# Tokens placed beside the router, two experts to a region, and ScalarE's share of the feed-forward

### Which function is being tuned?

```python
x = x + cross_attention_0(layernorm(x), ctx, mask)
h = layernorm(x)                                     # "x" of the feed-forward
so = softmax(gelu(batchnorm(conv_so(h))) @ so_lw.T + so_lb)   # 512 scores a token
si = softmax(gelu(batchnorm(conv_si(h))) @ si_lw.T + si_lb)   # conv: 4 neighbours to 1
x = x + (h @ w) * top32(so) + (h * top32(si)) @ w + bias
x = x + cross_attention_1(layernorm(x), ctx)
h = layernorm(x); logits = h @ gate_w.T              # 8 logits a token
sel = argmax(logits); rw = sigmoid(max(logits))
for e in range(8):                                   # each token goes to one expert
    xs = h * (rw * (sel == e))
    out += (xs @ w_up[e].T) * silu(xs @ w_gate[e].T) @ w_down[e].T
x = x + out
```

### What was edited?

- The places are worked out group by group (`choose`, `put`) on VectorE beside the router, with the counts of each group on TensorE, and GpSimd scatters a group when its places are there. So that a place doesn't depend on later groups, experts 2r and 2r+1 share region r of the sorted buffer, one filled from its start and the other from its end. A table of the first row of every slot is made after the last group (`table`), and each reload reads its row from it. The buffer grows from 4992 to 17024 rows, and its padding is written after the loads of attention 1's weights instead of at the start.
- The router's loops are unrolled; its constants and `gate_w` are made and loaded early.
- The small parameters of the batch norm are loaded at the start, the statistics pass no longer waits for the other feed-forward loads, and the rows for the bias follow it.
- ScalarE does the normalisations of the statistics pass and of the feed-forward, and the scaling of the sparse product into `fsm`; GpSimd adds `ftmp` and `fsm` to the residual in two operations, where VectorE had combined them. VectorE's reciprocal waits for `f_sum`.

```diff
+REGION = (TILES + 1) * P
+SORTED_ROWS = E // 2 * REGION + P
...
-            pool.wait_ge(sem("all_ve"), layer + 1)
+            pool.wait_ge(sem("all_ve"), 2 * layer + 1)
             pool.tensor_tensor(rs_all[:], ve_all[:], expo[:], ALU.pow).then_inc(sem("all_rs"), 1)
+            if layer == 0:
+                pool.wait_ge(sem("all_rs"), 1)
+                pool.tensor_tensor(ve_all[:], mv_all[:, :, 0], rs_all[:], ALU.mult).then_inc(sem("all_ve"), 1)
...
-            dve.wait_ge(sem("all_rs"), 1)
-            doubled(dve, normalise, convolve)
+            doubled(dve, lambda g, par: None, convolve)
...
+        def act_normalise(act, g, t):
+            tile = bass.ds(g * GT + t, 1)
+            return act.activation(fxn[:, t, :], tile_of(xr, g, t), ACT.Identity, bias=neg_all[:, tile],
+                                  scale=rs_all[:, tile])
         def act_stats(act):
+            def normalise(g, t):
+                hold(act, "t_tp", at(STAT, "t_tp", g, t + 1))
+                act_normalise(act, g, t).then_inc(sem("t_xn"), 1)
             def feature_major(g, par):
                 for t in range(GT):
                     act.wait_ge(sem("t_tp"), at(STAT, "t_tp", g, t + 5))
                     act.activation(sxT[par][:, :, P * t:P * t + P], bank[t][:].rearrange("p (c n) -> p c n", c=C),
                                    ACT.Copy).then_inc(sem("t_te"), 1)
+                    if not (isinstance(g, int) and g == GROUPS - 1):
+                        normalise(g + 1, t)
             def keep(g, par):
                 for n in range(2):
                     act.wait_ge(sem("t_xc"), at(STAT, "t_xc", g, 7 + n))
                     act.activation(xc[n][:, bass.ds(g * GW, GW)], ge[:, n, :], ACT.Copy).then_inc(sem("t_cp"), 1)
+            act.wait_ge(sem("all_ve"), 2)
+            act.activation(neg_all[:], ve_all[:], ACT.Copy, scale=-1.0).then_inc(sem("all_neg"), 1)
+            act.wait_ge(sem("all_neg"), 1)
+            for t in range(GT):
+                normalise(0, t)
...
         def pool_ffn_add(pool, g, t):
             pool.wait_ge(sem("f_xb"), at(FFN, "f_xb", g, t + 1))
+            hold(pool, "full_free", at(FFN, "full_free", g, t + 3))
+            pool.tensor_tensor(tile_of(xr, g, t), tile_of(xr, g, t), ftmp[:, t % 2, :], ALU.add)\
+                .then_inc(sem("f_in"), 1)
+            pool.wait_ge(sem("f_in"), at(FFN, "f_in", g, t + 1))
             hold(pool, "f_sum", at(FFN, "f_sum", g, t + 3))
             pool.tensor_tensor(tile_of(xr, g, t), tile_of(xr, g, t), fsm[:, t % 2, :], ALU.add)\
                 .then_inc(sem("f_x"), 1)
...
+        def act_ffn_normalise(act, g, t):
+            hold(act, "f_xs", at(FFN, "f_xs", g, t + 1))
+            act_normalise(act, g, t).then_inc(sem("f_xn"), 1)
+        def act_ffn_in(act, g, t):
+            act.wait_ge(sem("in_done"), at(FFN, "in_done", g, t + 1))
+            act.wait_ge(sem("f_rc"), at(FFN, "f_rc", g, t + 1))
+            act.wait_ge(sem("f_x"), at(FFN, "f_x", g, t + 1))
+            act.activation(fsm[:, t % 2, :], bank[6 + t % 2][:], ACT.Identity, bias=0.0, scale=frc[:, t % 2, 1:2])\
+                .then_inc(sem("f_sum"), 1)
         def act_ffn_group(act, g, before, following):
             def turned(i):
                 act.wait_ge(sem("f_tp"), at(FFN, "f_tp", g, i + 1))
...
                 one = earlier(g, before, t, 1)
                 if one:
                     act_sparse_turned(act, *one)
+                two = earlier(g, before, t, 2)
+                if two:
+                    act_ffn_in(act, *two)
                 if t == 0:
+                    act_ffn_normalise(act, g, GT - 1)
                     turned(3)
+                elif following is not None:
+                    act_ffn_normalise(act, following, t - 1)
...
-            def normalise(g, t):
-                hold(dve, "f_xs", at(FFN, "f_xs", g, t + 1))
-                dve.tensor_scalar(fxn[:, t, :], tile_of(xr, g, t), mv_all[:, bass.ds(g * GT + t, 1), 0],
-                                  rs_all[:, bass.ds(g * GT + t, 1)], ALU.subtract, ALU.mult)\
-                    .then_inc(sem("f_xn"), 1)
-
             def gated(g, t):
                 dve.wait_ge(sem("f_rc"), at(FFN, "f_rc", g, t + 1))
                 dve.wait_ge(sem("f_sel"), at(FFN, "f_sel", g, 2 * t + 2))
                 dve.wait_ge(sem("full_done"), at(FFN, "full_done", g, t + 1))
+                dve.wait_ge(sem("f_x"), at(FFN, "f_x", g, t + 1))
                 dve.scalar_tensor_tensor(ftmp[:, t % 2, :], bank[4 + t % 2][:], frc[:, t % 2, 0:1], selv[:, 0, :],
                                          ALU.mult, ALU.mult).then_inc(sem("full_free"), 1)
-            def combine(g, t):
-
-                dve.wait_ge(sem("full_free"), at(FFN, "full_free", g, t + 3))
-                dve.wait_ge(sem("in_done"), at(FFN, "in_done", g, t + 1))
-                dve.wait_ge(sem("f_x"), at(FFN, "f_x", g, t + 1))
-                dve.scalar_tensor_tensor(fsm[:, t % 2, :], bank[6 + t % 2][:], frc[:, t % 2, 1:2], ftmp[:, t % 2, :],
-                                         ALU.mult, ALU.add).then_inc(sem("f_sum"), 1)
-
...
-                    if k == 0 and two:
-                        combine(*two)
-                    if k == 1:
-                        if upcoming:
-                            normalise(*upcoming)
-                        if one:
-                            gated(*one)
+                    if k == 1 and one:
+                        gated(*one)
                     if k == 2:
                         dve.wait_ge(sem("f_ex"), at(FFN, "f_ex", g, 2 * t + 4))
+                        if earlier(g, before, t, 2):
+                            dve.wait_ge(sem("f_sum"), at(FFN, "f_sum", g, t + 1))
                         dve.reciprocal(frc[:, t % 2, :], fsum[:]).then_inc(sem("f_rc"), 1)
...
             def load(k, r, tile):
+                row = sp.value_load(slot_ri[0:1, bass.ds(k, 1)], min_val=0, max_val=SORTED_ROWS - P)
                 sp.dma_start(x_rows[:, bass.ds(tile, 1), :].rearrange("p a d -> p (a d)"),
-                             xs_dram[bass.ds(k * P, P), :]).then_inc(sem(f"tx_in{r}"), 16)
+                             xs_dram[bass.ds(row, P), :]).then_inc(sem(f"tx_in{r}"), 16)
...
+            def choose(g):
+                tiles = slice(g * GT, g * GT + GT)
+                dve.wait_ge(sem("g_lg"), g + 2)
+                dve.tensor_copy(lgt[:], bank[5][:, 0:GT * E].rearrange("p (t e) -> p t e", e=E))\
+                    .then_inc(sem("g_cp"), 1)
+                dve.wait_ge(sem("g_cp"), g + 2)
+                dve.tensor_reduce(top_v[:, tiles], lgt[:], AX.X, ALU.max).then_inc(sem("s_top"), 1)
+                dve.wait_ge(sem("s_top"), g + 1)
+                then(dve.tensor_tensor(below[:], lgt[:], bc(top_v[:, tiles], E), ALU.not_equal))
+                then(dve.scalar_tensor_tensor(cand[:], below[:], float(E), over(iota_e[:], GT), ALU.mult, ALU.add))
+                then(dve.tensor_reduce(selx[:], cand[:], AX.X, ALU.min))
+                dve.tensor_tensor(onehot[:, g % 2, :, :], over(iota_e[:], GT), bc(selx[:], E), ALU.is_equal)\
+                    .then_inc(sem("s_onehot"), 1)
+            def put(g):
+                tiles = slice(g * GT, g * GT + GT)
+                dve.wait_ge(sem("s_exp"), g + 1)
+                then(dve.tensor_scalar(rwe[:, tiles], rwe[:, tiles], 1.0, None, ALU.add))
+                then(dve.reciprocal(rw[:, tiles], rwe[:, tiles]))
+                dve.tensor_tensor(x_rows[:, tiles, D + 1], rs_all[:, tiles], rw[:, tiles], ALU.mult)\
+                    .then_inc(sem("s_scales"), 1)
+                dve.wait_ge(sem("s_counts"), g + 1)
+                then(dve.tensor_copy(own[:], bank[7][:, 0:GT * E].rearrange("p (t e) -> p t e", e=E)))
+                for t in range(GT):
+                    at_tile = g * GT + t
+                    then(dve.tensor_tensor(base[:, at_tile + 1, :], base[:, at_tile, :], own[:, t, :], ALU.add))
+                dve.tensor_tensor(rank[:], bank[6][:, 0:GT * E].rearrange("p (t e) -> p t e", e=E),
+                                  base[:, tiles, :], ALU.add).then_inc(sem("s_counted"), 1)
+                dve.wait_ge(sem("s_counted"), g + 1)
+                then(dve.tensor_tensor(prod[:], rank[:], over(sign[:], GT), ALU.mult))
+                then(dve.tensor_tensor(rank[:], prod[:], over(first[:], GT), ALU.add))
+                then(dve.tensor_tensor(prod[:], rank[:], onehot[:, g % 2, :, :], ALU.mult))
+                then(dve.tensor_reduce(posf[:], prod[:], AX.X, ALU.add))
+                dve.tensor_copy(posi[:, tiles], posf[:]).then_inc(sem("places"), 1)
+            def table():
+                then(dve.tensor_scalar(tot[:], base[:, TILES, :], float(P - 1), None, ALU.add))
...
+                then(dve.tensor_tensor(place[:], bc(slot_i[:], E), over(start[:, 0:E], SLOT_TILES), ALU.subtract))
+                then(dve.tensor_tensor(place[:], place[:], over(odd[:], SLOT_TILES), ALU.add))
```

(131 more changed lines are left out.)

148 lines of the change are left out of this document (42 added, 106 removed).

### Where does the old version spend its time?

How to read it: one execution, slowest core, us unless ns; L and a number is a source line. 1 busy time by engine, 2 the same in 40 slices (tenths; PEclk the granted TensorE clock), 3 DMA queues, 4 the chain that set the end, 5 groups by cost and what they waited for, 6 DMA issues and landing times.

```text
span 2225.0 us, 24843 instructions
## 1 busy us (share of the span) xinstructions
PE 1881.1 (85%) x6786; PEld 911.2 (41%) x6787; DVE 1288.3 (58%) x2630; ACT 677.6 (30%) x1302; POOL 586.1 (26%) x522
## 2 busy tenths in 40 slices
PE   5699899999984479889887689999999987269997
PEld 3344444444432433334333344444444434134443
DVE  5666756666433989999997544444544333224443
ACT  3144335333541443333332322232222322101110
POOL 1134324333441025454445120011101001321111
PEclk9799999999997579999999889999999998679999
DMA  9100110000003000000000000000000005332220
GB/s 322 57 29 7 34 34 29 6 16 10 16 0 98 9 1 1 1 1 1 1 0 28 16 0 1 1 0 1 0 1 0 1 1 205 119 119 81 78 79 34
DMA packets 45153, 79.85 MB, mean 36 GB/s; under 512 B 14334, under 2 KB 18430, under 8 KB 43136
## 3 DMA queue, kind: packets, MB, share of 16 engines
q1 hardware_dynamic: 39376, 61.92, 8.6%
q0 software_dynamic: 5680, 16.85, 2.0%
HBM read 51.60 MB, written 28.98 MB: 36 GB/s over the span
## 4 chain that ended last, share of the span: by engine, by line
PE 57%; DVE 16%; issue 15%; POOL 5%; ACT 4%; DVEq 1%; DMA 1%; SPq 0%; ACTq 0%; POOLq 0%
PE bank L510 9%; PE bank L616 8%; PE bank L1447 6%; PE bank L1463 3%; DVE mtmp L819 3%; PE bank L588 3%; PE bank L593 3%; PE bank L591 2%; PE bank L557 2%; PE bank L594 2%; DVE m L1203 2%; PE bank L527 2%; DVE Wk L1212 2%; POOL sorted_tokens L1427 1%; PE bank L563 1%
## 5 line engine op out<-in xcount | busy, mean ns | idle before, releaser
L510 PE MATMUL bank<-xnT,wq 128*128 128x512 f32 x512 | 250.3, 624 | 4.2 <-DVE mtmp L819 1.5
L328 POOL TENSOR_TENSOR probs<-probs,mk_a 128x512 f32<-128x512 f32 x128 | 163.0, 1301 | 261.9 <-ACT probs L702 261.8
L616 PE MATMUL bank<-wo,attnT 128*128 128x512 f32 x512 | 224.8, 592 | 0.0
L1447 PE MATMUL bank<-w_in,mxT 128*128 x312 | 142.5, 600 | 2.1 <-DVE mxT L1513 2.1
L510 PEld LDWEIGHTS bank<-xnT,wq 128*128 128x128 f32 x512 | 94.2, 196 | 120.9 <-issue 114.3
L616 PEld LDWEIGHTS bank<-wo,attnT 128*128 128x128 f32 x512 | 96.6, 191 | 109.7 <-issue 104.8
L350 POOL TENSOR_TENSOR rcl<-rc,rch 128x256 fp32r<-128x256 f32 x32 | 23.3, 729 | 436.6 <-ACT rch L764 436.6
L702 ACT ACTIVATE probs<-bank 128x512 f32<-128x512 f32 x160 | 88.3, 596 | 136.3 <-PE bank L563 99.5
L795 DVE SCALAR_TENSOR_TENSOR ql<-bank,bq,qh 128x512 fp32r<-128x512 f32 x32 | 24.0, 751 | 180.3 <-ACT qh L687 180.3
L704 ACT ACTIVATE probs<-bank 128x512 f32<-128x512 f32 x160 | 87.7, 597 | 131.9 <-PE bank L563 104.2
L1212 DVE MATCH_REPLACE8 Wk<-m,Wk 128x512 f32<-128x512 f32 x192 | 127.8, 671 | 0.0
(11 more groups left out here) (233 smaller groups left out, 3573.5 us busy)
## 6 DMA issues: line engine op xcount, KB each, us to landing
sorted_tokens<-pad_row SPq DMA_DIRECT2D x1, 10062.0 KB, 38.1
x_res<-sorted_tokens SPq DMA_DIRECT2D x39, 258.0 KB, 2.7
x_res<-in_x SPq DMA_DIRECT2D x8, 1024.0 KB, 5.4
w_in<-in_w_in SPq DMA_DIRECT2D x8, 1024.0 KB, 14.7
w_down<-in_w_down SPq DMA_DIRECT2D x8, 512.0 KB, 14.7
mk_t<-in_mask SPq DMA_DIRECT2D x8, 308.0 KB, 2.9
wk<-in_wk SPq DMA_DIRECT2D x2, 1024.0 KB, 8.5
wv<-in_wv SPq DMA_DIRECT2D x2, 1024.0 KB, 9.8
```

The costliest lines, as they stand in the source:

```text
L328: pool.tensor_tensor(pr[:, u % 10, :], pr[:, u % 10, :], (mk_a if j < 4 else mk_b)[:], ALU.add)\
L510: mm = pe.matmul(qm(u)[:], wq[:, c, P * q:P * q + P], xnT[:, c, :], start=(c == 0), stop=(c == C - 1), skip_group_check=True)
L616: mm = pe.matmul(out_bank(t)[:], attnT[:, q, P * t:P * t + P], wo[:, q, :], start=(q == 0), stop=(q == QUADS - 1))
L1447: mm = pe.matmul(bank[2 + j][:], txT[:, j, P * c:P * c + P], w_in_sb[:, bass.ds(e * (C * D) + c * D, D)], start=(c == 0), stop=(c == C - 1))
```

### How fast was the old version?

| what | value |
| --- | --- |
| time, three executions | 2222.11, 2229.31, 2229.09 us; median 2229.09 |
| the profiled execution | 2226.91 us; its span 2225.0 us |
| busy in the span | PE 1881.1, DVE 1288.3, ACT 677.6, POOL 586.1 us |
| mean granted TensorE clock | 0.922 |
| statistics pass (first normalised tile to last statistics) | about 719 to 785 us |
| feed-forward | about 787 to 1222 us |
| last residual sum of attention 1 to first router transpose | 1852.2 to 1863.6 us |
| router, one group (from one normalisation to the next) | 4.58 us |
| weights of the experts moving | 1862 to about 1895 us, up to 424 GB/s |
| places: first operation to last | 1904.7 to 1919.0 us |
| first scatter to last landing | 1919.35 to 1961.7 us |

### What was predicted before the run?

The prediction took VectorE to bound the feed-forward, a late start and VectorE the statistics pass, and serial sorting and scatters the stretch behind the router: 2229 - 28 - 17 - 25 = 2159 us, range 2130 to 2188.

### Did it help?

Run time went down by 3.6%.

The changed kernel takes 2147.34 us (median of four runs, 2141.14 to 2149.79) against 2229.2 us before (four runs): a ratio of 0.9636, with a 95% interval of 0.9606 to 0.9665. The profiled execution took 2149.79 us with a span of 2147.6 us, 77.4 us less than the span before.

What follows compares the result with a forecast made beforehand.

Steps and rivals of the forecast that it cites:

- some 53 us of its work: Feed-forward: normalisation (0.99 us) and one combining operation (0.74 us) leave VectorE in each of 32 tiles.
- TensorE's 11.5 us a tile: Feed-forward: TensorE's 367.1 us over 32 tiles, in a tile of 12.9 us, keeps VectorE's relief from being fully gained.
- hold it at 12.0: Feed-forward: expected tile time of 12.0 us after the change.
- The reciprocal's new wait: Feed-forward: ScalarE's late sum couples three engines, a tile grows 2.5 us (80 in all), 2267 us; slower 0.03.
- 28 us saved: Feed-forward: total gain expected from tiles of 12.0 us.
- start 11 us earlier: Statistics pass: with small parameters early it waits only for GpSimd's powers, saving 11 us.
- save 8 by pace: Statistics pass: without four normalisations on VectorE, groups fall from 8.1 to about 7 us, saving 8 us.
- groups of about 7 us: Statistics pass: the exchange between ScalarE and TensorE sets the group at about 7 us, down from 8.1.
- Two us were to be given back: Statistics pass: bias rows now behind the pass cost 2 us, leaving net 17 us.
- forecast 25 us: Router and scatters: reloads near 1935 us and a router starting 1 to 2 us earlier save 25 us.
- the scatters vanish beside the router: Behind the router: 32 scatters of 1.26 us are hidden beside it, except for the last group's.
- the group grows from 4.6 to some 7 us: Router: some 20 small dependent VectorE operations in each group lengthen it from 4.6 to some 7 us.

### Why was the prediction right, and where its steps missed?

The main cause of the 82 us (77.4 in the span) is work and transfers taken off the engine or the queue that a stage waited for, in three places: two operations a tile taken from VectorE in the feed-forward (29.9 us, shown by putting them back), 28 of 32 scatters laid beside the router (35.9 us, shown by holding them back; the longer router gave 13 of them back), and a statistics pass that starts 11.4 us earlier, by the chain of waits, and runs 7.9 us shorter, shown by giving VectorE its normalisations back. A further 8 us come from an effect that was not foreseen.

**The feed-forward, forecast 28 us, measured 37.9.** The prediction said that VectorE sets the tile of 12.9 us, that some 53 us of its work go, and that TensorE's 11.5 us a tile, with a reciprocal that waits for ScalarE, would hold it at 12.0. The limit was read rightly. With the two operations back on VectorE the stage took 421.6 us, without them 391.7: 29.9 us, near the 28 forecast. (The forecast's own prices, 0.99 and 0.74 us in 32 tiles, make 55 us of work, not 53.) A tile takes 11.7 us on average now: 10.9, 11.3, 10.9 and 14.2. So the 12.0 came out nearly right from two misses against each other. The bound of 11.5 us a tile was TensorE's work with stretches at half the clock in it; 934 matmuls of the stage took 367.1 us before and take 349.7 at a clock of 0.99, or 10.9 us a tile. And the long tile was not in the forecast. The long one is where TensorE also turns the four tiles of a group; ScalarE evicts the last of these ahead of the exponentials that GpSimd's selection waits for, and VectorE waits for the selection, 21.9 us in eight times. The reciprocal's new wait, which the prediction feared, costs 1.2 us in the whole stage. The step that missed is "28 us saved": it left out what stood around the work moved, 8.0 us outright, and the clock.

- 8.0 us didn't come from the two operations: with them put back, the stage is still 8.0 us shorter than before. Some 1.5 of them lie ahead of VectorE's first product. In the kernel before VectorE lost 10.2 us in five waits of 2 us, each at the turn of its loop over groups, and one queue moved 33 packets of instructions in that stretch. In the kernel with the two operations put back the loop is the same, the waits are gone and 8 such packets are left. The instructions ahead of the loop are fewer there. That the loop's place in the program decides it was not tried apart. The Trainium skill, "Runtime: NRT & Kernel Launch", section "Instruction fetch mechanics", says that a taken branch to a target outside the two pages held makes the engine wait for a fetch; the waits and the packet counts agree with it.
- The clock is a part of the 29.9 us. With the operations on VectorE, TensorE was 90% busy and at a granted clock of 0.95: in some stretches it ran at 1.2 GHz instead of 2.4. Eight transposes more for each tile lifted that to 0.99 and gave back 7.8 us. In the changed kernel TensorE is 93% busy and the clock is 0.99 without any help. So 22.1 us, from 413.8 to 391.7, are left for VectorE's work with the clock at 0.99 on both sides. In the kernel before, the same transposes gave back 5.4 us of its feed-forward, and no more, since the waits at the loop's turn stayed.

**The statistics pass, forecast 17 us, measured 19.3.** It was to start 11 us earlier, since it no longer waits for the last parameter load: 11.4, and 12.0 when VectorE normalises again and only the early load is kept. It was to save 8 by pace: 7.9, and 7.9 come back when VectorE normalises again. That this number came out is luck, because the step behind it missed: groups of about 7 us, set by the exchange between ScalarE and TensorE. VectorE still sets the pace, busy for 42.9 of 44 us, and a group takes 6.3 us instead of 8.0. That saves 9.9 us, and 2.0 are lost at the front, where VectorE's first convolution comes 7.4 us after the first normalisation instead of 5.4. Two us were to be given back for the bias rows behind the pass; they delay the first logits by some 0.4 us only, because they run beside the last batch-norm steps.

**The router and the scatters, forecast 25 us, measured 23.0** (from attention 1's last sum to the first reload, 109.6 us before and 86.6 after). In three more traces with this router it took 82.3, 84.3 and 84.4 us, so the gain is 23 to 27 us. The forecast's own figures, a first reload at 1935 instead of 1961.8 us and a start 1 to 2 us earlier, make some 28 and not 25. That the scatters vanish beside the router is right: held back until all places are known, they cost 35.9 us. The step that missed is "the group grows from 4.6 to some 7 us". It grew to 8.4 in the last four groups. Without a wait for the counts a group takes VectorE 5.8 to 6.3, but its places wait for counts that TensorE makes behind sixteen transposes, and these ran at half the clock in most groups, 3.69 us instead of 2.19. Where they ran at the full clock in the same order, the wait was 0.8 us instead of 2.5 and the group took 6.7 to 6.8, near the forecast: so what it lacked is the half clock, 1.7 us a group. With the counts issued ahead, and nothing else changed, the waits went from 13.8 to 0.9 us in all, a group took 5.8 to 5.9 us at the full clock and 6.3 in the one that ran partly at half of it, the stretch became 9 to 13 us shorter, and the kernel took 2132.5 us. So at the full clock the order costs 0.9 us a group, and the clock costs much only where the counts stand behind the transposes. What made the clock fall was not tried.

**The padding, forecast nothing, none seen.** 25 MB more are written, under the statistics pass and the feed-forward (350 GB/s in the first of them), and no wait in either names them. No run leaves them out.

**The attention stages, not in the forecast.** Attention 0 ended 4.5 us later in the changed kernel's trace. Its instructions are the same but for the loads and the padding, and in five more kernels with this program up to there it ended at 699.6 to 702.8 us, so most of this is the scatter of single executions. The two traces with the program of the kernel before ended at 698.3 and 698.4, so 1 us or more of it may be the change's.

The total of 2159 us was 12 us too high, inside the range of 2130 to 2188. In the traces the gain is 7.4 us above the 70 forecast: 9.9 us more in the feed-forward, 2.3 more in the statistics pass, 2.0 less in the router, and some 2.8 less in the stretches for which nothing was forecast. The other 4.5 us come from the profiled executions, of which the one before lay below its median and the one after above.

### What carries over to other kernels?

Take work from the engine that paces a stage, and then count three gains, not one: the work, the clock of TensorE once its gaps close, and waits at loop turns that may come or go with the length of the code. Read which engine paces the stage afterwards from a window inside it: over the whole statistics pass ScalarE and VectorE looked equally busy, inside it VectorE was busy all the time. When a long transfer is laid beside a stage, look at what the bookkeeping for it waits for in every engine's queue: here one small count behind sixteen transposes cost 9 to 13 us, and swapping two calls took it away. Before you trust a "same code" control, compare its waits for issue with those of the kernel that it stands for.

### What did the runs show of the hardware?

- A turn of VectorE's loop over groups cost 2.0 us of waiting (10.2 us in five) in one program and nothing in another with the same loop.
- In the router TensorE was busy for 7.0 of 8 us with transposes and small matmuls, at a granted clock of 0.50; with the counts ahead and the groups closer together it was busy for 4.6 of 6 us at 1.00, in two windows behind one at 0.72. The same program had the clock full in one later group of one trace and in none of another, and took 73.8 and 78.0 us for the whole stretch. A busy TensorE in the profile need not be one at full clock: at half clock the same work fills more of the window.
- The normalisation took 0.55 us on VectorE where GpSimd was quiet (statistics pass before), 0.99 us beside it (feed-forward before), and 0.81 us on ScalarE, where a plain copy of the same size takes 0.60 to 0.63. The Trainium skill, "ScalarE: Activation LUTs", section "What ACT_TABLE_LOAD costs", gives about 93 ns for each scale or bias read from a pointer. An estimate from that figure and the plain copy, with two pointers, is 0.79 to 0.82 us, and the trace agrees.
- GpSimd issued a scatter of 128 rows every 1.26 us, and that held beside VectorE's small operations; beside VectorE's normalisations one of the three steps within a group took 1.5 us.
